# Loads of the lead that wait for one another in a fused attention and feed-forward kernel

**Profile.** How to read it: one execution, slowest core, us unless ns; L and a number is a source line. 1 busy time by engine, 2 the same in 40 slices (tenths; PEclk the granted TensorE clock), 3 DMA queues, 4 the chain that set the end, 5 groups by cost and what they waited for, 6 DMA issues and landing times.

```text
span 808.0 us, 13002 instructions; the slowest of 8 cores (798.4 to 808.0 us)
## 1 busy us (share of the span) xinstructions
PE 690.2 (85%) x3764; PEld 297.1 (37%) x3764; DVE 447.4 (55%) x748; ACT 516.5 (64%) x686; POOL 115.1 (14%) x214
## 2 busy tenths in 40 slices
PE   1479897789899999999999978999999999994673
PEld 0244343334344344344434423333333334342221
DVE  3613756676655444633433322476767767674597
ACT  2344146444688686887877858878878888884010
POOL 0010011212121122112111322011011011001000
PEclk9879999999999999999999989999999999998697
DMA  9994466825356050116100263112222232323122
GB/s 209 250 156 75 88 134 142 181 62 129 83 121 139 15 145 14 37 31 108 25 14 14 38 95 111 74 34 72 79 80 66 80 92 66 99 86 93 53 64 91
DMA packets 78483, 71.60 MB, mean 89 GB/s; under 512 B 60368, under 2 KB 62672, under 8 KB 78416
## 3 DMA queue, kind: packets, MB, share of 16 engines
q1 hardware_dynamic: 71728, 59.63, 28.8%
q0 software_dynamic: 6688, 11.14, 9.2%
HBM read 60.66 MB, written 8.52 MB: 86 GB/s over the span
## 4 chain that ended last, share of the span: by engine, by line
PE 61%; issue 11%; DMA 9%; DVE 9%; ACT 6%; SPq 1%; another core or an unknown queue 1%; POOL 1%; DVEq 0%; ACTq 0%; POOLq 0%
PE yab L658 17%; PE sps L626 11%; PE pj L583 8%; PE pj L567 8%; PE pj L611 5%; PE pj L602 5%; PE pj L576 5%; ACT Pr L989 5%; DMA wkb<-wk 3%; DMA zr<-yev 2%; DMA xin<-xkv 1%; DMA zb<-zscr 1%; SPq L1095 1%; DVE lnst L684 1%; DVE Vsb L707 1%
## 5 line engine op out<-in xcount | busy, mean ns | idle before, releaser
L989 ACT ACTIVATE Pr<-sps,negc 128x1024 bf16<-128x1024 f32 (+1 forms) x416 | 430.0, 1079 | 125.4 <-PE sps L628 117.2
L658 PE MATMUL yab<-Pr,Vsb 128*65 128x512 bf16 (+2 forms) x960 | 209.9, 346 | 6.4 <-DVE yev L786 4.2
L1034 POOL TENSOR_TENSOR Pr<-Pr,mk_sb 128x172 bf16<-128x172 bf16 x192 | 98.9, 535 | 548.1 <-ACT Pr L989 548.1
L626 PE MATMUL sps<-QY,Ksb 64*128 64x512 bf16 (+2 forms) x480 | 135.6, 348 | 18.8 <-ACT Pr L989 15.9
L628 PE MATMUL sps<-QY,Ksb 64*128 64x512 bf16 (+2 forms) x480 | 137.0, 351 | 0.0
L658 PEld LDWEIGHTS yab<-Pr,Vsb 128*65 128x65 bf16 x960 | 100.6, 112 | 89.5 <-issue 15.6
L602 PE MATMUL pj<-wpb,QY 128*128 128x512 bf16 x256 | 69.4, 403 | 16.5 <-DVE QY L797 11.2
L626 PEld LDWEIGHTS sps<-QY,Ksb 64*128 64x128 bf16 x480 | 35.4, 93 | 118.3 <-issue 110.5
L567 PE MATMUL pj<-fmA,wkb 128*128 128x384 bf16 x256 | 53.2, 354 | 21.7 <-DMA wkb<-wk 13.4
L707 DVE TENSOR_TENSOR Vsb<-pj,bvb 128x512 bf16<-128x512 f32 x48 | 33.0, 690 | 64.7 <-PE pj L583 54.3
L576 PE MATMUL pj<-fmQ,wqb 128*128 128x512 bf16 x256 | 61.3, 383 | 3.3 <-ACT QY L972 2.6
(11 more groups left out here) (90 smaller groups left out, 627.4 us busy)
## 6 DMA issues: line engine op xcount, KB each, us to landing
xin<-xkv SPq DMA_DIRECT2D x21, 512.0 KB, 5.1
zb<-zscr SPq DMA_DIRECT2D x32, 256.0 KB, 3.7
xr<-xq SPq DMA_DIRECT2D x16, 512.0 KB, 3.7
out<-xr SPq DMA_DIRECT2D x16, 512.0 KB, 2.7
xin<-xq SPq DMA_DIRECT2D x12, 512.0 KB, 5.5
wkb<-wk POOLq DMA_DIRECT2D x2, 1024.0 KB, 21.8
wqb<-wq POOLq DMA_DIRECT2D x2, 1024.0 KB, 21.9
wvb<-wv POOLq DMA_DIRECT2D x2, 1024.0 KB, 19.0
```

The costliest lines, as they stand in the source:

```text
L626: PE.matmul(sps[s % 2][:, 0, off:off + w], Ksb[0:64, g, hp, kc:kc + 128], QY[0:64, t, hp, n0:n0 + w], start=True, stop=True, tile_position ...
L658: mm = PE.matmul(yab[0:65, 512 * hd + n0:512 * hd + n0 + w], Vsb[:, c, 65 * h:65 * h + 65], Pr[:, s % 4, hd, off:off + w], start=first, st ...
L989: A.activation(out=Pr[:, s % 4, :, 0:wide], in_=sps[s % 2][:, :, 0:wide], func=AF.Exp, bias=negc[:, k:k + 1], scale=0.125).then_inc(s_exp, 1)
L1034: op = G.tensor_tensor(out=view, in0=view, in1=mk[:, j:j + 1, :].broadcast_to([128, 2, BAND]), op=ALU.mult)
```

**Old kernel.**

| | us |
|---|---|
| median of 3 runs | 809.08 |
| lowest, highest | 807.44, 843.97 |
| the profiled execution | 809.25 |
| its span on the slowest core (core 1) | 808.0 |
| spans of the 8 cores | 798.4 to 808.0 |

**Computes.**

```python
def reference(x, Wq, bq, Wk, bk, Wv, bv, Wp, bp, W, b, logits, u):
    # attention: causal, and columns with index % 4 == 3 masked out
    h = layernorm(x)
    q, k, v = heads(h @ Wq + bq), heads(h @ Wk + bk), heads(h @ Wv + bv)
    att = softmax(where(mask == 0, -inf, q @ k.T / sqrt(64)))
    x = x + layernorm((att @ v) @ Wp + bp)
    # feed-forward: one of 8 matrices, chosen by argmax(log_softmax(logits) - log(-log(u)))
    return x + layernorm(layernorm(x) @ W[idx] + b[idx])
```

**Change tried.** Two kinds of waits are added or moved. On GpSimd the first query load is issued only when the second half of the key weights has landed, and the first value load only when the first half of the query weights has. On SyncE, tiles 3 to 5 (and the small constants behind them) wait for tile 0 to land and no longer for its normalization; tiles 6 to 9 wait for the second key half and no longer for the first; tiles 10 to 12 wait for the second query half as well. No load changes its size, and no engine's order of work changes.

```diff
             if kind == "weights":
                 load("wk", wkb, wk_d, 0)
                 load("wk", wkb, wk_d, 1)
+                G.wait_ge(s_w["wk", 1], 16)
                 load_rows("wq", wqb, wq_d, 0)
                 load_rows("wq", wqb, wq_d, 1)
+                G.wait_ge(s_w["wq", 0], 16)
                 load_rows("wv", wvb, wv_d, 0)
                 load_rows("wv", wvb, wv_d, 1)
...
             if i < 10:
                 if i == 3:
-                    S.wait_ge(s_apply, 1)
+                    S.wait_ge(s_lead[0], 16)
                 if i == 6:
-                    S.wait_ge(s_w["wk", 0], 16)
+                    S.wait_ge(s_w["wk", 1], 16)
                 S.dma_start(out=x_of(i)[:], in_=src[row:row + 128, :]).then_inc(s_lead[i], 16)
             else:
+                if i == 10:
+                    S.wait_ge(s_w["wq", 1], 16)
                 S.wait_ge(s_apply, i - 2 if i >= 13 else i % 3 + 1)
                 S.dma_start(out=x_of(i)[:], in_=src[row:row + 128, :]).then_inc(s_tok[i % 3], 16)
```

**Estimate beforehand.** The 16 DMA engines were taken as the bound behind TensorE's load waits: weights 44.6 plus tokens 25.7 us, with the handover some 73. Value projections start 84.7 - 73 = 12 us earlier, so 809 - 12 = 797 us, range 791 to 806.

**Effect.** Faster: a run takes 1.4% less time than it did.

| | before | after |
|---|---|---|
| median | 809.90 us (4 runs) | 798.75 us (4 runs) |
| ratio, 95% interval | | 0.9858 (0.9824 to 0.9892) |
| slowest core of the profiled execution | 808.0 us | 794.6 us (core 1 in both) |
| spans of the 8 cores | 798.4 to 808.0, mean 802.0 | 786.7 to 794.6, mean 792.6 |

The account below looks back on a forecast made before the run.

Parts of the forecast that it names:

- The key half, forecast to land at 29 to 31 us: Second half of the key weights: with seven token tiles behind it, it lands near 29 to 31 us instead of 45.6.
- The sum that is given for it: Second key load: seven token tiles, 12.4 us of DMA engine time, go behind it, against a landing at 45.6 us.
- Its two prices: DMA engine time per load: about 7.4 us for each of six weight loads, about 1.8 us for a token tile.
- The handover gap of about 2 us: DMA engines behind the key weights: about 2 us with nothing under way, moving the 71.0 us bound to some 73.
- key projections run on at full clock, tiles 6 to 9 land in time between 35 and 46, and queries can start near 51: TensorE after the second key half: no stop for tiles; query projections start near 51 us instead of 68.6, ending near 67.
- the value weights become the wait that ends last: Value projections: ready at 67 us, they then meet the DMA bound and wait for the value weights until some 73.
- The 12 us that were to be kept: Start of the value projections: of 16 us won at the key weights, 84.7 - 73 = about 12 us are kept.
- The rival that would have ended slower: Weight loads alone need some 17.6 us each, six end near 107, time 831 us; slower by over 2% given 0.04.

**Why the prediction was right, and where it was not.**

The main cause, outright: **3.5 MB of token tiles, seven of 512 KB, no longer share the DMA engines with the second half of the key weights.** The key half lands at 32.7 us instead of 45.1 as the mean of the cores, and the projections of the lead behind it begin that much earlier, less a new stop of 4.2 to 6.3 us. With tiles 6 and later held behind the second key half and nothing else of the change, it landed at 31.2 us and the value projections started at 79.3 us instead of 83.4. The Trainium skill, page "DMA: Bandwidth & Descriptors", section "Issuing engines are not separate DMA queues", says that DMAs of different issuing engines "ultimately run on the same 16 DMA engines and interleave with each other"; the runs agree, with 25.5 us from issue to landing beside the tiles and 11.5 without them.

- **The key half, forecast to land at 29 to 31 us, was right in size.** It landed at 30.6 us on the core that was read, 32.7 as the mean. The sum that is given for it does not lead to that range, though: 12.4 us of tiles taken off 45.6 make 33.2, and where the rest was to come from is not said. As the mean of the cores the landing moved by just these 12.4 us (45.1 to 32.7), so the sum was better than the range. Its two prices held: about 7.4 us of engine time for a weight load (7.2 in the changed kernel) and 1.8 for a tile.
- **The handover gap of about 2 us was right in kind.** There are two such gaps, and the DMA engines' slices on core 1 show at most 1.6 and 2.2 us left idle. There the loads took 53.9% + 30.2% of 80 us, 67.3 us, instead of 70.2, and the value weights landed at 70.6 us, not at 73; as the mean of the cores they landed at 73.3 instead of 70.5, near the forecast. The Trainium skill, same page, section "Anatomy of one DMA — SWDGE (gpsimd) path", gives some 2 us of fixed cost for a DMA that GpSimd issues, mostly until its completion is known. The slices that fall at each of the two handovers agree with such a cost.
- **The step that failed is "key projections run on at full clock, tiles 6 to 9 land in time between 35 and 46, and queries can start near 51".** Tile 6 landed near 36, as forecast, and that was not in time. In VectorE's order the normalization of tile 5, landed long before, stands behind the statistics of tile 6, and it ran only after them. TensorE stood still for 5.8 us and ran its next 16 matmuls in 5.24 us, where 16 at the full clock took 2.76. Queries started at 59.5 us, 28.9 us after the key half; before, it had been 68.6 - 45.6 = 23.0 us. Of the 15.0 us won at the key weights, 5.9 were lost again here. With tile 6 released with the first key half, the value projections started at 74.1 us, 2.7 us earlier than the change's 76.8 on the same chip, though the key half landed 1.0 us later. The step also left out the query weights: their second half, which every query unit needs, landed at 53.3 us (56.3 as the mean), so that a start near 51 was out of reach even without the stop.
- **So "the value weights become the wait that ends last" was wrong as well.** They lay ready for 5.0 us (70.6 to 75.6) when their projections began, 3.8 us as the mean of the cores (73.3 to 77.1). The bound was about where the forecast had it, but the projections came later still. With tile 6 released with the first key half it came close: the weights landed at 72.5 us and their projections started at 74.1.
- **The 12 us that were to be kept were 9.1 us on the core read and 6.3 us as the mean of the cores** (83.4 to 77.1). The time came out near the forecast 797 us even so, and that was in part luck: the kernel before was slower in the first comparison than in the others: 809.1 us as a mean beside 805.6 in a second one, where the changed kernel took 798.8 us (798.3 in the first) and the ratio was 0.9921. There the mean span of the cores fell by 6.3 us (798.1 to 791.8), just what the lead had gained. What made up the rest of the 11 us first measured is not known; the cores' spans had already drawn apart from the lead's gain by 3 us in that comparison (6.3 us at the value projections, 9.4 at the end; core by core the difference was -2.5 to 6.2). So the forecast was right in sign and range; its sum was 5.7 us too large on the lead (12 against 6.3), and most of that was made up by a start of 809 us that was 3.5 us above the 805.6 of the second comparison.
- **The rival that would have ended slower**, weight loads that need 17.6 us each when alone, was refuted at once: the second key half took 8.60 us alone on core 1, and 8.5 to 11.1 on the eight cores.

Two terms that the forecast left out:

- **The parts are not additive.** GpSimd's waits alone gave 0.998, all the tile waits alone 0.9965, both together 0.9921, each beside a kernel before that took 805.4 to 805.6 us as a mean. The intervals of these ratios are wide enough that the times alone leave it open; the starts of the value projections show it, 1.9 and 2.5 us earlier with the parts and 6.3 with both. Holding the tiles back makes tile 6 the next thing waited for. It arrives 9.1 us after its issue when a query load is already in the queue, and 5.6 us when the query weights wait too. So the weight waits are worth little by themselves (1.9 us at the value projections) and 3.8 us on top of the tile waits (80.9 to 77.1). A second pair says the same: on top of the one wait of tiles 6 and later behind the second key half they brought the start from 79.3 to 74.5 us.
- **One part of the change costs time.** Releasing tiles 3 to 5 after tile 0's landing and not after its normalization puts them beside the first key half earlier. With that release and the wait of tiles 10 to 12 taken out again, the key half landed at 30.7 us instead of 32.7, the value projections started at 74.5 instead of 76.8, and the mean span was 789.6 instead of 791.8 us. The two were taken out together. Tiles 10 to 12 are issued only after the key half, so its 2 us belong to tiles 3 to 5; how the rest divides was not tried. The tile waits without GpSimd's two point the same way: 80.9 us and a mean of 803.1 with the earlier release of tiles 3 to 5 and the wait of tiles 10 to 12, 79.3 us and 799.4 (two runs) with the one wait behind the key half alone. With the earlier release gone the query weights are close to being the next wait: on one core TensorE already waited 0.26 us for their second half.

**What to carry to other kernels.**

When transfers fill the DMA engines, holding back those that nobody needs yet moves the landing of the one that is needed, and its new time can be worked out from the engine time of each load. Then go on to the next thing waited for, and look for it in every engine's order: an instruction for a late tile that stands ahead of one for an early tile turns "not needed yet" into "needed now" (here on VectorE, and behind it on ScalarE). Try the parts of such a change alone and together, since a wait that is worth nothing alone may be what shortens the next transfer.

**What the runs showed of the hardware that was not expected.**

- A lead's gain went through to the end of the kernel nearly one for one: gains at the value projections of 1.9, 2.5, 4.1, 6.6, 7.7, 8.9 and 9.3 us against the 83.4 of the kernel before came with mean spans shorter by 1.0, 2.2, 3.3, 6.3, 8.5, 8.5 and 8.4 us. The 83.4 is of the one profiled execution of the kernel before.
- Cores with the same program and the same chip fell into two groups in the lead. With tile 5 normalized first, the value projections started at 73.2 to 73.8 us on four cores and at 77.7 to 78.2 on the other four. The groups already show in the landing of tile 6, at 34.5 to 36.1 us on the four and at 38.9 to 39.4 on the others. What sorts the cores into them is open.
- The low clock moves with the stop, and less of it is left in the changed kernels: over 20 to 60 us the mean granted clock was 0.825 before, 0.901 with the change and 0.951 without the earlier tiles 3 to 5, where two of the cores kept 1.00 throughout.
